# Two expert layers: rows grouped by expert into 15 blocks of 256, moved by indirect transfers, with weights read per block

## The diff under test

Each row is written twice, by indirect transfers from GpSimd, to a scratch array in DRAM in which the rows of an expert lie together; each expert's part begins at a multiple of 256 rows, and 15 blocks of 256 hold any routing of 2048 row copies. A count of the chosen rows by matmuls with a triangle of ones and with ones gives each row's places. The scratch array is cleared once, in the first cross attention. Each block's expert is found on the chip, and its weights and biases are read by one indirect transfer from a table with one line for each of 8 x 128 partitions. A block is loaded (SyncE), turned, run through its expert, and stored to a second scratch array. At the end 16 indirect transfers bring the two outputs of each row back, and VectorE adds them to X, times their shares. The raw weights have two buffers in place of one.

The diff, cut to its core (the rest re-uses semaphores across stages, renames, or computes offsets on VectorE):

```diff
+BLOCK = 2 * P
+BLOCKS = TOPK * NT // BLOCK + E_MOE - 1
+def clear_sorted(k, st):
+    sp = k.nc.sync
+    sp.wait_ge(*st.at('zeros', 1))
+    for L in (2, 3):
+        sp.dma_start(k.dram[f'sorted{L}'].rearrange("(s p) d -> p s d", p=P),
+                     k.zeros[:].unsqueeze(1).broadcast_to([P, BLOCKS * 2, D])).then_inc(st[f'cleared{L}'], 16)
...
+    v.tensor_tensor(second[:], chosen[:], first[:], ALU.subtract).then_inc(*did.up())
...
+def expert_places_dve(k, st, counted, block_no, part, first, second, weights, row_of, place, share):
+    v, n = k.nc.vector, E_MOE
...
+    v.wait_ge(*st.at('rank_mm', 1))
...
+    v.tensor_tensor(ended[:], end[:].unsqueeze(1).broadcast_to([P, BLOCKS, n]),
+                    block_no.unsqueeze(2).broadcast_to([P, BLOCKS, n]), ALU.is_le).then_inc(*did.up())
+    v.tensor_tensor(pos[:], counted[:, 0:T, :], start[:].unsqueeze(1).broadcast_to([P, T, n]), ALU.add).then_inc(*did.up())
+    v.wait_ge(*did.now())
+    v.tensor_reduce(which[:], ended[:], AX, ALU.add).then_inc(*did.up())
+    v.tensor_tensor(picked[:, 0], first[:], pos[:], ALU.mult).then_inc(*did.up())
...
+    v.tensor_scalar(row_of[:], which[:], part, None, ALU.add).then_inc(st['row_of'], 1)
+    v.tensor_copy(place[:], chosen_at[:]).then_inc(st['place'], 1)
...
+    v.tensor_reduce(share[:], picked[:, 2:4], AX, ALU.add).then_inc(st['share'], 1)
...
+    UPS = 2 if gated else 1
+    PAIRS = NF // 2
+    W_OUT = UPS * C * F
+    W_ALL = W_OUT + NF * D
+    PIECES = [(j * C * F, (j + 1) * C * F) for j in range(UPS)] + [(W_OUT, W_ALL)]
+    NP = len(PIECES)
+    sorted_rows, done_rows = dram[f'sorted{L}'], dram[f'done{L}']
...
+    raw = [st.tile(f"raw{i}", [P, W_ALL + UPS * NF]) for i in range(2)]
+    parts = [st.tile(f"parts{i}", [P, 2, W_ALL], F32R) for i in range(2)]
...
+    rows = [st.tile(f"rows{i}", [P, 2, D]) for i in range(2)]
+    x_parts = [st.tile(f"x_parts{i}", [P, 2, C, BLOCK], F32R) for i in range(2)]
+    hid = [st.tile(f"hid{i}", [FT, 2, NF, BLOCK], F32R) for i in range(2)]
...
+    done = [st.tile(f"done{i}", [P, 2, D]) for i in range(2)]
+    back = raw[0][:, 0:2 * T * D].rearrange("p (t d) -> p t d", d=D) if gated else st.tile("back", [P, 2 * T, D])
...
     def sp():
         sp = nc.sync
...
+        sp.dma_start(places[:], dram['c_places']).then_inc(st['route_in'], 16)
+        sp.wait_ge(*st.at('sent', 16 * 2 * T))
+        def load_rows(j):
+            sp.dma_start(rows[j % 2][:], sorted_rows[j * BLOCK:(j + 1) * BLOCK].rearrange("(s p) d -> p s d", p=P)
+                         ).then_inc(st[f'rows_in{j % 2}'], 16)
+        load_rows(0)
+        load_rows(1)
+        for j in range(BLOCKS):
+            if j + 2 < BLOCKS:
+                sp.wait_ge(*st.at('x_mm', j + 1))
+                load_rows(j + 2)
+            sp.wait_ge(*st.at('done', j + 1))
+            sp.dma_start(done_rows[j * BLOCK:(j + 1) * BLOCK].rearrange("(s p) d -> p s d", p=P), done[j % 2][:]
+                         ).then_inc(st[f'stored{j % 2}'], 16)
     def pe():
         pe = nc.tensor
...
+        pe.wait_ge(*st.at('chosen', 1))
+        pe.matmul(ps[:, COUNTS, 0:(T + 1) * n], lower, chosen_none[:].rearrange("p t e -> p (t e)"), start=True, stop=False)
+        for t in range(T):
+            mm = pe.matmul(ps[:, COUNTS, (t + 1) * n:(T + 1) * n].rearrange("p (t e) -> p t e", e=n), ones,
+                           chosen_none[:, t:t + 1, :].broadcast_to([P, T - t, n]), start=False, stop=(t == T - 1))
+        mm.then_inc(st['rank_mm'], 1)
...
+        def turn_rows(j):
+            bank = TURNED + j % 2
+            if j >= 2:
+                pe.wait_ge(*st.at('x_lo', j - 1))
+            pe.wait_ge(*st.at(f'rows_in{j % 2}', 16 * (j // 2 + 1)))
+            for c in range(C):
+                for s in range(2):
+                    mm = pe.transpose(ps[:, bank, c * BLOCK + s * P:c * BLOCK + (s + 1) * P], rows[j % 2][:, s, c * P:(c + 1) * P],
+                                      k.cst['ident'][:])
+            mm.then_inc(st['x_mm'], 1)
+        def hidden(j):
+            w, x = parts[j % 2], x_parts[j % 2]
+            pe.wait_ge(*st.at('x_lo', j + 1))
+            if j == 0:
+                pe.wait_ge(*st.at('bias_added', T))
...
                     for c in range(C):
                         for q, (a, b) in enumerate(PASSES):
...
+                            w0 = PIECES[u][0] + c * F + m * FT
+                            mm = pe.matmul(ps[0:FT, bank, at * BLOCK:(at + 1) * BLOCK], w[:, a, w0:w0 + FT], x[:, b, c, :],
+                                           start=(c == 0 and q == 0), stop=(c == C - 1 and q == 2))
+                mm.then_inc(st['up_mm'], 1)
+        def out(j):
+            pe.wait_ge(*st.at('hid_lo', PAIRS * (j + 1)))
+            pe.wait_ge(*st.at('w_lo', NP * (j + 1)))
+            if j:
+                pe.wait_ge(*st.at('done', j))
+            for s in range(2):
                 for m in range(NF):
                     for q, (a, b) in enumerate(PASSES):
...
+                        mm = pe.matmul(ps[:, OUT, s * D:(s + 1) * D], hid[j % 2][:, a, m, s * P:(s + 1) * P],
+                                       parts[j % 2][0:FT, b, W_OUT + m * D:W_OUT + (m + 1) * D], start=(m == 0 and q == 0),
+                                       stop=(m == NF - 1 and q == 2))
+            mm.then_inc(st['o_mm'], 1)
+        turn_rows(0)
+        for j in range(BLOCKS):
+            hidden(j)
+            if j + 1 < BLOCKS:
+                turn_rows(j + 1)
+            if j:
+                out(j - 1)
+        out(BLOCKS - 1)
     def act():
...
+        def cut(j, i):
+            w0, w1 = PIECES[i]
+            if i == 0:
+                a.wait_ge(*st.at(f'raw_in{j % 2}', 16 * (j // 2 + 1)))
+            if j >= 2:
+                if i == NP - 1:
+                    a.wait_ge(*st.at('o_mm', j - 1))
                 else:
...
+                    a.wait_ge(*st.at('up_mm', NF * (j - 1)))
+            a.copy(parts[j % 2][:, 0, w0:w1], raw[j % 2][:, w0:w1]).then_inc(st['w_hi'], 1)
+        def rows_high(j):
+            a.wait_ge(*st.at('x_mm', j + 1))
+            if j >= 2:
+                a.wait_ge(*st.at('up_mm', NF * (j - 1)))
+            a.copy(x_parts[j % 2][:, 0], ps[:, TURNED + j % 2, :].rearrange("p (c t) -> p c t", c=C)).then_inc(st['x_hi'], 1)
+        for i in range(NP):
+            cut(0, i)
+        rows_high(0)
+        for j in range(BLOCKS):
+            for q in range(PAIRS):
+                f = hid_f[(PAIRS * j + q) % 2]
+                for u in range(2):
+                    m = 2 * q + u
+                    a.wait_ge(*st.at('up_mm', ups_out(j, m if gated else 2 * q + 1)))
+                    if m == 0:
+                        a.wait_ge(*st.at('bias', j + 1))
...
+                if j + 1 < BLOCKS and q < NP - 1:
+                    cut(j + 1, q)
+                a.wait_ge(*st.at('up_out', ups_out(j, 2 * q + 1)))
+                if j >= 2:
+                    a.wait_ge(*st.at('o_mm', j - 1))
+                a.copy(hid[j % 2][:, 0, 2 * q:2 * q + 2, :], f[:]).then_inc(st['hid_hi'], 1)
+            if j + 1 < BLOCKS:
+                rows_high(j + 1)
+                cut(j + 1, NP - 1)
     def pool():
         p = nc.gpsimd
...
+        def read_weights(j):
+            p.indirect_dma_start(raw[j % 2][:], None, dram[name + 'table'],
+                                 bass.IndirectOffsetOnAxis(ap=row_of[:, j:j + 1], axis=0)).then_inc(st[f'raw_in{j % 2}'], 16)
+        p.wait_ge(*st.at('row_of', 1))
+        read_weights(0)
+        p.wait_ge(*st.at('place', 1))
+        p.wait_ge(*st.at('xn', T))
+        p.wait_ge(*st.at(f'cleared{L}', 16))
+        for t in range(T):
+            for i in range(2):
+                p.indirect_dma_start(sorted_rows, bass.IndirectOffsetOnAxis(ap=place[:, i, t:t + 1], axis=0), xn[:, t, :],
+                                     None).then_inc(st['sent'], 16)
+        read_weights(1)
+        for j in range(BLOCKS):
+            for i, (w0, w1) in enumerate(PIECES):
+                p.wait_ge(*st.at('w_hi', NP * j + i + 1))
+                p.tensor_tensor(parts[j % 2][:, 1, w0:w1], raw[j % 2][:, w0:w1], parts[j % 2][:, 0, w0:w1].bitcast(F32),
                                 ALU.subtract).then_inc(st['w_lo'], 1)
+            if j + 2 < BLOCKS:
+                p.wait_ge(*st.at('w_lo', NP * (j + 1)))
+                p.wait_ge(*st.at('bias', j + 1))
+                read_weights(j + 2)
+        p.wait_ge(*st.at('w_lo', NP * BLOCKS))
+        p.wait_ge(*st.at('bias', BLOCKS))
+        for i in range(2):
+            p.wait_ge(*st.at(f'stored{i}', 16 * ((BLOCKS + 1 - i) // 2)))
+        for t in range(T):
+            for i in range(2):
+                p.indirect_dma_start(back[:, 2 * t + i, :], None, done_rows,
+                                     bass.IndirectOffsetOnAxis(ap=place[:, i, t:t + 1], axis=0)).then_inc(st[f'back{t}'], 16)
     def dve():
...
+        v.memset(chosen_none[:, T, :], 0.0)
         v.wait_ge(*st.at('logits', 1))
```

(158 more changed lines are left out.)

141 lines of the change are left out of this document (53 added, 88 removed).

## The program it belongs to

```python
def _L2_ffn_ref(x, centroid, Wg, bg, W1, b1, W2, b2):      # E = 8, K = 2, D = 256, H = 684
    d2 = jnp.sum(xs * xs, axis=-1, keepdims=True) + jnp.sum(centroid * centroid, axis=-1)[None, :] - 2.0 * (xs @ centroid.T)
    dist = jnp.sqrt(jnp.maximum(d2, 1e-12))
    w, sel = jax.lax.top_k(dist, K)
    w = jax.nn.softmax(w.astype(jnp.float32), axis=1).astype(x.dtype)
    we = jnp.zeros((T, E), dtype=x.dtype).at[jnp.arange(T)[:, None], sel].add(w)
    out = jnp.zeros_like(xs)
    for e in range(E):
        h = jax.nn.silu(xs @ Wg[e] + bg[e]) * (xs @ W1[e] + b1[e])
        out = out + we[:, e:e + 1] * (h @ W2[e] + b2[e])

def _L3_ffn_ref(hidden_states, router_w, w1, b1, w2, b2):  # H = 256, F = 512, E = 8, K = 2
    logits = jnp.einsum('th,eh->te', x, router_w)
    topk_logits, topk_idx = jax.lax.top_k(logits, K)
    probs = jax.nn.softmax(topk_logits, axis=-1)
    combine = combine.at[jnp.arange(T)[:, None], topk_idx].add(probs.astype(x.dtype))
    hmid = jnp.einsum('th,efh->etf', x, w1) + b1[:, None, :]
    hmid = jax.nn.gelu(hmid, approximate=False)
    y = jnp.einsum('etf,ehf->eth', hmid, w2) + b2[:, None, :]
    out = jnp.einsum('eth,te->th', y, combine)
```

## Where the time went without the edit

| | us |
|---|---|
| median of 3 runs | 4708.85 |
| lowest, highest | 4707.19, 4713.68 |
| the profiled execution, its own time | 4705.95 |
| its span in the profile | 4704.6 |
| stage of the gated experts (layer 2), in the trace | 3132 to 3590 |
| stage of the other experts (layer 3), in the trace | 4480 to 4705 |

### One profiled run, no edit

One profiled execution on the slowest core, in us unless ns is written; L12 is line 12 of the kernel. 1 busy time (PEld: TensorE's weight loads), 2 busy tenths in 40 slices (PEclk: granted clock), 3 DMA queues, 4 the chain that ended last, 5 costly groups with the idle time before them and its releaser, 6 DMA issues. The chain is left out here.

```text
span 4704.6 us, 101125 instructions
## 1 busy us (share of the span) xinstructions
PE 4263.6 (91%) x41976; PEld 3386.7 (72%) x41976; DVE 3130.7 (67%) x7563; ACT 2186.8 (46%) x2988; POOL 1512.5 (32%) x1592
## 2 busy tenths in 40 slices
PE   8999999648999999688999999469999999999689
PEld 6888886427888886366888887248887888888368
DVE  5777776776777776715777777464444777777644
ACT  4555554244555554223555555223433555555345
POOL 3434341203332331404656563232211332332221
PEclk9999999769999999867999999769999999999889
DMA  3212120002111110002111110011101111110011
GB/s 85 61 47 64 48 61 16 21 0 60 33 40 33 40 37 22 1 18 69 49 58 51 58 51 23 15 37 37 54 19 46 33 40 33 40 37 16 15 46 37
DMA packets 113944, 181.96 MB, mean 39 GB/s; under 512 B 11104, under 2 KB 102480, under 8 KB 113488
## 3 DMA queue, kind: packets, MB, share of 16 engines
q1 hardware_dynamic: 113488, 175.49, 12.6%
HBM read 174.42 MB, written 1.05 MB: 37 GB/s over the span
## 5 line engine op out<-in xcount | busy, mean ns | idle before, releaser
L575 ACT COPY prob_t<-ps 128x1024 f32<-128x1024 f32 x512 | 518.7, 1013 | 1230.4 <-PE ps L465 1230.4
L465 PE MATMUL ps<-c_ident,prob 128*128 128x128 f32 (+1 forms) x6656 | 924.3, 280 | 9.9 <-ACT prob L711 9.9
L465 PEld LDWEIGHTS ps<-c_ident,prob 128*128 128x128 f32 (+1 forms) x6656 | 712.0, 141 | 221.1 <-issue 208.2
L711 ACT ACTIVATE prob<-prob,nmx 128x1601 f32<-128x1601 f32 x512 | 829.9, 1627 | 1.2 <-DVE nmx L626 1.1
L495 PE MATMUL ps<-wv,ctx 128*128 128x256 f32 x4992 | 706.4, 290 | 3.1 <-DVE vals L585 3.1
L481 PE MATMUL ps<-ctx,wk 128*128 128x400 f32 (+1 forms) x3072 | 687.6, 359 | 7.8 <-POOL ctx L773 3.8
L495 PEld LDWEIGHTS ps<-wv,ctx 128*128 128x128 f32 x4992 | 619.3, 186 | 16.6 <-DVE vals L585 4.0
L575 DVE COPY prob_t<-ps 128x1024 f32<-128x1024 f32 (+1 forms) x384 | 403.5, 1051 | 326.3 <-PE ps L465 326.3
L617 DVE CUSTOM_DVE_ANT_0 prob<-ps,mk 128x400 f32<-128x400 f32 (+2 forms) x1024 | 526.4, 570 | 97.1 <-PE ps L453 93.3
L620 DVE TENSOR_SCALAR_CACHE_REDUCE prob<-ps 128x400 f32<-128x400 f32 (+2 forms) x1024 | 526.7, 571 | 67.9 <-PE ps L453 60.8
L510 PE MATMUL ps<-prob_t,vals 128*32 128x128 f32 x13312 | 548.8, 279 | 0.6 <-DVE prob_t L575 0.6
(11 more groups left out here) (308 smaller groups left out, 4789.4 us busy)
## 6 DMA issues: line engine op xcount, KB each, us to landing
raw_ctx<-in_ctx_t SPq DMA_DIRECT2D x120, 400.0 KB, 3.2
raw_ctx<-in_ctx_t SPq DMA_DIRECT2D x60, 402.0 KB, 5.0
raw_ctx<-in_ctx_t SPq DMA_DIRECT2D x60, 399.0 KB, 3.2
mk<-in_mask_f SPq DMA_DIRECT2D x32, 400.2 KB, 5.4
mk<-in_mask_i SPq DMA_DIRECT2D x16, 800.5 KB, 4.3
raw_w<-in_L_ffn_w SPq DMA_DIRECT2D x16, 684.0 KB
raw_wout<-in_L_ffn_wout SPq DMA_DIRECT2D x8, 684.0 KB
raw_w<-in_L_ffn_w SPq DMA_DIRECT2D x8, 512.0 KB
```

The source lines that it names most:

```text
L465: mm = pe.transpose(ps[0:w, turn_bank(u, i) + a, r * P:(r + 1) * P], prob[u % 2][:, r, x * P:x * P + w], cst['ident'][:])
L575: copy(prob_t[0:w, ring(u, i), 0:nb, :], ps[0:w, turn_bank(u, i):turn_bank(u, i) + nb, :]).then_inc(st[sem], 1)
L711: a.activation(prob[h % 2][:, r, :], prob[h % 2][:, r, :], ACT.Exp, bias=nmx[:, r:r + 1], accum_out=den[h % 2][:, r:r + 1]).then_inc(st['e ...
```

## Expected

TensorE was taken to end both expert stages before the change, transfers to bound a block after it. 4709 - 224 (loops from 592 to 368 us) + 92 (routing and indirect transfers) gave 4577 us, range 4490 to 4690.

## Measured

New time over old: 0.982, so faster.

| | us |
|---|---|
| before, median of 4 runs | 4708.02 (4706.19 to 4713.68) |
| after, median of 4 runs | 4623.25 (4620.30 to 4625.82) |
| ratio after / before, with its 95% interval | 0.982 (0.9809 to 0.9832) |
| span of the profiled execution after | 4623.5 |

The kernel became 84.8 us faster, 1.8%. The two traces put this in three pieces per layer. "Front" runs from the stage's start to its first expert matmul, "loop" from there to the end of the last one, "tail" from there to the next stage (or the store of the output).

A forecast was written before the change was run, and what follows sets the result against it.

The forecast's parts named there:

- fewer rows: Both expert stages: 3840 rows in place of 8192 take 293 us off TensorE, all on the path, though not all stays.
- The fixed part: Ahead of the first block and behind the last, in both layers: 21 us and 25 us, twice, 92 us added.
- the assumed price: Indirect transfers ahead of and behind the blocks: 1.3 us each, assumed because no profile row prices one.
- picture of the front: Ahead of the first block: a 7 us counting step, 16 indirect writes partly hidden by the bias chain, a first block's fetch.
- the price of a gated block: Gated layer's loop: a block moves 2.2 + 0.5 MB, 15 us at 182 GB/s, put at 16 us, 240 us in all.
- the chains: In-order chains within a block of either expert layer: they raise 15 to 16 us gated and leave 8.5 us other.
- The other layer: Second expert layer's loop: transfers of 1.05 + 0.5 MB take 8.6 us a block, put at 8.5 us, 128 us in all.

## Review

### Why the prediction was right on the side and high on the gain

- **Outcome.** Forecast were 4577 us with a range of 4490 to 4690 and a chance of 0.88 of being faster; measured were 4623.25 us, 84.8 us faster (ratio 0.982, 0.9809 to 0.9832). The time lies in the range, and the gain is 64% of the 132 us forecast. A gain of 1.8% is under the 2% at which a change counts as faster here, so the chances were off: "same" had been given 0.02.
- **Main cause: fewer rows.** The forecast said that TensorE sets the end of both expert stages and that 3840 rows in place of 8192 free it. That held. With 32 blocks of 256 rows in place of 15, the old number of rows in the new form, the kernel took 5086.81 us, 463.6 us more than with 15. All else in the change costs: at 8192 rows the new form is 378.8 us slower than the old one. The 17 blocks that aren't run win more than that, and the balance is the 84.8 us.
- **The fixed part was right.** Forecast were 21 us ahead of the first block and 25 us behind the last, twice, 92 us in all, from an assumed 1.3 us for an indirect transfer. The traces show 24.1 and 18.9 us ahead, 26.3 and 26.7 us behind, 96.0 us. One transfer occupies GpSimd for 0.95 to 0.97 us and is followed by 0.30 us of issue, so the assumed price was close, without a row behind it. With half of the 64 left out the kernel took 40.7 us less, 1.27 us each: those 32 stood on the path one after the other. The forecast's picture of the front holds too. In layer 2 the writes run beside the adding of the output biases and end 9.3 us behind it; then the load of the first rows takes 8.4 us.
- **The step that missed: the price of a gated block.** The forecast took the transfers as the bound of a block, 2.7 MB at 182 GB/s for 15 us, made it 16 us with the chains, and so 240 us for layer 2's loop. It took 280.5 us, 18.5 us a block, and this 40.5 us is nearly the whole miss of 46 us. The bound itself was wrong. Reading half of each table line changed nothing (4625.95 us), and the table reads run at up to 440 GB/s (mean of a 3 us window). With GpSimd's splits cut short and all transfers kept, a block took 13.2 us, less than the 15 us of that bound. The 182 GB/s was the mean of an 8 us stretch of the old kernel in which the transfer engines were busy for 0.60 of the time; in 2 us of it they moved 311 GB/s. A mean over partly idle time was taken for a limit.
- **What holds a block instead.** GpSimd's splitting of the weights holds VectorE. The forecast compared each engine's own time with TensorE's 13.6 us and found GpSimd's 9.9 us below it; but VectorE's operations between SBUF tiles were held while GpSimd computed, and the low part of the next rows, which TensorE needs, stood behind them in VectorE's order. The forecast put nothing for this. The subtraction of the hidden values took a mean of 1.49 us in that loop, and the copy of 12 biases a partition 3.13 us. With the splits cut to 64 columns from the third block on they took 0.69 and 0.17 us, the block 13.2 us, and the kernel 4549.81 us, 73.4 us less, with all transfers kept. 13.2 us is TensorE's own work, near the forecast's 13.6 us.
- **The page on it.** The Trainium skill, page "SBUF — State Buffer", section "SBUF: two separate sides", says that VectorE and GpSimd share a port pair under an exclusive lock, which an operation of VectorE with two SBUF inputs or in a two-port mode (as an fp32 copy within SBUF) needs. This case's trace agrees: VectorE's scalar-tensor-tensor operation with a PSUM input took 0.48 us at 3341.18 us while GpSimd was at work, and the subtraction with two SBUF inputs 3.30 us in place of 0.69 us.
- **The clock adds to the price of the wait.** TensorE idles some 3.1 us before each block of layer 2 from the third on, and the granted clock is then 0.50 (1.2 GHz) for some 3.5 to 5.5 us. With the idle time filled by products that nobody uses, the clock stayed at 1.00, the block's first product took 8.76 us in place of 10.0 to 11.5 us, the block 17.3 us in place of 18.5 us, and the kernel 15.3 us less. So the clock is the smaller part of the 5.3 us that a block stood above TensorE's own 13.2 us. The Trainium skill, page "TensorE: Matmul & The Clock Gate", section "Why this matters for your kernels", warns against such gaps between bursts; by that rule, the trace agrees, with 0.50 behind a gap of 3.15 us in layer 2 and 1.00 in layer 3's steady loop, where TensorE's two waits of a block are each 0.2 to 1.6 us.
- **The other layer was right in size by luck.** Forecast were 8.5 us a block and 128 us in all, measured 8.4 and 127.6 us, but the forecast came from a transfer bound at 182 GB/s. With half of each table line read the block stayed at 8.3 us, and with short splits it fell to 7.7 us. In that last run TensorE still waits 1.2 to 1.9 us a block for the load of the next rows, which SyncE issues behind the store of an earlier block; separating the two wasn't tried, so that part is open.
- **A smaller repair wins less than its row.** With the bias copy moved to ScalarE the kernel took 4598.77 us, 24.5 us less and not the 47 us that 3.13 us in each of 15 blocks would make. The next subtraction took over the hold, up to 6.7 us for one.

### What to carry to other kernels

Skipping work that an engine at its limit does (here 53% of the rows) pays even when the bookkeeping is dear, but price the fixed part by counting the serial transfers: leaving out 32 of the 64 was worth 40.7 us here. Read a rate together with the busy share of the transfer engines beside it before it is used as a limit. When the limit of one engine falls, don't compare busy times alone; look which operations of VectorE and GpSimd overlap between SBUF tiles, as GpSimd stretched VectorE's more than four times here (0.69 us to 3.30 us). A wait of TensorE of some 3 us also cost time at half clock behind it, where one of 1.4 to 1.6 us did not (11.15 us against 8.75 us for the same product), so weigh a wait with the window that follows it.

### What the runs showed of the hardware that wasn't expected

- A copy of 12 values a partition on VectorE took 3.13 us beside GpSimd's subtraction, and 0.17 us without it.
- VectorE isn't always let in between two operations of GpSimd: one subtraction of 0.69 us took 6.71 us, through two back-to-back operations of 6.25 us together, and one copy of 12 values a partition 10.04 us, beside three of 9.53 us together.
- Table lines of 17 KB a partition, read by one indirect transfer, came at up to 440 GB/s in a 3 us window, while such a read cost GpSimd 0.96 us.
- 3.3 us of useless matmuls a block made the kernel 15.3 us faster, as they kept the clock at 1.00.
